# A fused two-layer graph kernel on 8 cores: early jumps, another order of the first loads, a late bias, later weight steps, and a join that changes its place

## The chip, the cores and the metric

The kernel runs on the 8 cores of one Trainium2 chip, without any exchange between them: each computes its own 416 output rows. The metric is the time of the slowest core on the device, in microseconds (us). The span of a profile goes from the first to the last instruction of the slowest core.

## The reference, cut to what matters

```python
h = jnp.maximum(_layernorm(x), 0.0)          # x: 3327 x 512
x = x + (adj @ (h @ weight) + bias)          # adj: 3327 x 3327, L0
h = jnp.maximum(_layernorm(x), 0.0)
x = x + attention(h, adj, pairs, Wq, bq, Wk, bk)
```

The attention of the second layer scores only pairs of nodes for which `adj` is exactly 1, and puts a fixed score on the diagonal. If no element of `adj` is 1, each row attends to itself alone, and the second layer's term is h itself. The kernel counts the ones; with these inputs there are none, and the long general path is skipped. So what runs is x1 = x + adj @ h @ weight + bias and out = x1 + relu(layernorm(x1)).

## The kernel before, in words

Each core has all of x and its own 416 columns of adj transposed (`adjT`), both in 26 tiles of 128 rows (T = 26). It computes G = h^T adj^T first and G @ weight afterwards. For precision, every f32 operand is split in two halves of f16 (`_hi`, `_lo`), and three products of them are summed.

**The loop over tiles.** For tile t, VectorE takes the statistics of x (`x_spread`, `x_variance`), POOL makes rstd and nmr (minus mean times rstd) of them, ScalarE makes a_hi of adjT (`adj_high`), h (`make_h`, into PSUM) and h_hi (`h_high`), and VectorE h_lo (`h_low`) and a_lo (`adj_low`). TensorE then runs 12 matmuls of 128 x 416, L599, L600 and L603. From tile 4 on, adjT is loaded and split two tiles at a time. The halves lie in rings of 8 tiles (RING), VectorE's statistics run 2 tiles ahead (LEAD). Tile 0 is treated apart: POOL scales its variance, VectorE makes `first_h`, and VectorE and ScalarE each make half of its h_hi. Ahead of it TensorE runs 18 warm-up matmuls and two that open the banks of block 2. POOL first makes `same_row`, by a memset and seven selections (L313), and only then waits for the first variance.

POOL also prepares the weights, in four slices: scale in place (w_raw, L332), w_hi (L337), w_lo (L342), each at the tile that SCALE_STEPS, HIGH_STEPS and LOW_STEPS name, behind that tile's nmr. It adds the bias to the own rows of x (L346) behind tile 25. ScalarE counts ones in single tiles of adjT at even tiles from 8 on (`count_ones`).

**Loads.** SP issues all loads in the order of need, except half (64 partitions) of x 0, x 1 and adjT 0, which ScalarE issues. The 1 MB of weights and the bias, one row copied to 128 partitions, come behind load 8 of adjT (tiles 12 and 13).

**The rows.** Own rows are three full blocks (0, 1, 2) and one of 32 rows (LAST), which is spread over four groups of 32 partitions; its statistics are joined across the groups by a small matmul with `same_row` (`parts_joined`). ScalarE makes g_hi, VectorE g_lo; TensorE makes block 0, LAST, block 1 and block 2. Block 2's banks are seeded with x1 by ScalarE (`seeded`) and its statistics are taken from PSUM. For each block VectorE takes the statistics, POOL rstd and nmr, ScalarE the rectified h2 (`rectified`), VectorE the sum, and SP or ScalarE store it. Two long counts of ones (12 and 6 tiles) lie between on ScalarE.

**Blocks of the program.** `own_rows` writes the tile work of each engine in the first program block and `finish_rows` the rest in the block `rows_end`, which lies behind the code of the general path. Each engine jumps there once (TensorE's product work stays ahead of its jump). ScalarE's first act there is a tiny Copy to `first_of_rows`.

Of the kernel before, what the change touches and what calls it, by code (L numbers as in the profile page):

```python
# [9 lines left out]
F32 = mybir.dt.float32  # L10
# [54 lines left out]
SCALE_STEPS = [11, 14, 17, 20]  # L65
HIGH_STEPS = [12, 15, 18, 21]
LOW_STEPS = [13, 16, 19, 22]
# [8 lines left out]
def gnn_kernel(nc, dram):  # L76
    with ExitStack() as ctx:
# [20 lines left out]
        finish_rows = own_rows(nc, dram, own, psum, stored, flag_made, ctx)  # L98
        for engine in engines:
            engine.br("rows_end")  # L100
# [24 lines left out]
        nc.switch_bb("rows_end")  # L125
        finish_rows()
# [11 lines left out]
def own_rows(nc, dram, own, psum, stored, flag_made, ctx):  # L138

    with ExitStack() as buffers:  # L140
# [46 lines left out]
        first_of_rows = sb("first_of_rows", [P, 1], F32)  # L187
# [64 lines left out]
        def load_half(engine, tensor, name, t, half, landed):  # L252
            of = slice(half * P // 2, (half + 1) * P // 2)
            engine.dma_start(tensor[of, t, :], dram[name][of, t, :]).then_inc(landed, 16)  # L254
# [10 lines left out]
        def load_adj(g):  # L265
            first, n = A_LOADS[g]
            nc.sync.dma_start(adjT[:, first:first + n, :], dram["adjT_own"][:, first:first + n, :]  # L267
                              ).then_inc(adj_in[g], 16)

        def x_landed(engine, t):  # L270
            engine.wait_ge(x_in[X_LOAD_OF[t]], 16 if t > 1 else 32)

        def adj_landed(engine, g):
            engine.wait_ge(adj_in[g], 16 if g > 0 else 32)

        def sync_loads(sp):
            first_loads(sp, 0)
            loaded = 2
            for g, (t, n) in enumerate(A_LOADS[1:], 1):
# [27 lines left out]

        def pool_tiles(pool):
            nc.gpsimd.memset(minus_half[:], -0.5).then_inc(half_made, 1)
# [40 lines left out]
        def pool_rows(pool):  # L350
# [29 lines left out]
        def act_tiles(act):  # L380
# [4 lines left out]
            def adj_high(s):  # L385
                t, n = A_STEPS[s]
                ring_free(t + n - 1)
                for g in range(A_LOAD_OF[t], A_LOAD_OF[t + n - 1] + 1):
                    adj_landed(act, g)
# [17 lines left out]
            first_loads(act, 1)  # L407
# [13 lines left out]
        def act_rows(act):  # L421

            nc.scalar.activation(first_of_rows[:], minus_limit[:], ACT.Copy)
# [4 lines left out]

            act.wait_ge(bias_added, LAST)
            act.wait_ge(banks_opened, 1)  # L430
            for cols, product in products[LAST - 1]:
                ins = nc.scalar.activation(product, x1[:, LAST - 1, cols], ACT.Copy, scale=PRODUCT_SCALE)
            ins.then_inc(seeded, 1)
# [7 lines left out]
            count_ones(act, LATE_COUNTS[0])  # L441
            rectified(0)
# [3 lines left out]
            store_block(act, 2, HALF_COLS[1], 2)  # L446

        def dve_tiles(dve):
# [769 lines left out]
```

## Time and profile before

| what | value |
| --- | --- |
| median of 3 runs | 87.2 us (86.93 to 87.33) |
| profiled execution: time, span of its slowest core | 87.82 us, 86.4 us |
| spans of the 8 cores | 86.4, 86.0, 84.6, 86.0, 85.4, 86.2, 85.4, 85.6 us |
| busy, share of the span | TensorE 83%, VectorE 72%, ScalarE 73%, POOL 55% |
| SP's first seven issues of loads, core 0 | from 1.05 to 4.96 us |
| warm-up matmuls end, core 0 | 8.54 us |
| one w_lo slice on POOL | 1157 ns |
| bias additions to x1 on POOL | 62.33 to 66.83 us |
| VectorE first adds a product | 71.77 us |
| TensorE on block 2 | 76.29 to 79.07 us |

Times within the profile are counted from the start of the span. Differences found there are carried over to the median, since one execution is about 0.6 us above it. A core whose engines wait less doesn't end earlier unless the wait lay on the chain that sets the end.

### The profile page before, as it was taken

To read this page: it belongs to the slowest core of one execution; us is meant where nothing else is said; L and a number is where in the kernel's file an instruction comes from. 1 tells how busy PE (TensorE), PEld (TensorE's weight loads), DVE (VectorE), ACT (ScalarE), POOL (GpSimd) and SP (SyncE) were. 2 spreads that over 40 slices of the span, in tenths; PEclk is the share of its full clock that TensorE was granted. 3 is DMA by queue.
4 is the path that set the end of the run, shared out by engine and by line. 5 is a ranking of instruction groups with operands and counts; after the bars stand their busy time and mean duration, and the time that the engine had idled before them with its cause. 6 is when DMAs were issued, how large, how long until landed. Compare 5 with 4: busy or idle time off the path is not lost.

```text
span 86.4 us, 1745 instructions; the slowest of 8 cores (84.6 to 86.4 us)
## 1 busy us (share of the span) xinstructions
PE 71.9 (83%) x432; PEld 37.6 (44%) x432; DVE 62.6 (72%) x136; ACT 63.1 (73%) x100; POOL 47.2 (55%) x88
## 2 busy tenths in 40 slices
PE   1999198999999999989699999999999599596000
PEld 1333145555555555445255555555555245274000
DVE  3146699899999999665999899799863186588440
ACT  0420379978999997597997999998990999993510
POOL 4522745463645635899199898698699100323400
PEclk9999999999999999999999999999999999999955
DMA  0788999999999989999999940000000000012160
GB/s 0 211 105 216 267 298 343 320 319 303 347 313 329 332 179 128 298 334 322 352 299 326 319 163 3 0 8 0 0 4 11 8 8 0 4 48 81 30 222 28
DMA packets 6055, 14.85 MB, mean 172 GB/s; under 512 B 788, under 2 KB 1940, under 8 KB 5908
## 3 DMA queue, kind: packets, MB, share of 16 engines
q1 hardware_dynamic: 5652, 14.15, 55.3%
q10 hardware_dynamic: 384, 0.50, 2.1%
q14 instruction: 14, 0.11, 0.4%
q8 instruction: 5, 0.08, 0.4%
HBM read 13.80 MB, written 0.85 MB: 170 GB/s over the span
## 4 chain that ended last, share of the span: by engine, by line
PE 30%; DMA 25%; SPq 18%; ACT 10%; DVE 6%; issue 5%; POOL 1%; DVEq 0%; ACTq 0%; POOLq 0%
DMA adjT<-adjT_own 25%; PE psum L599 10%; PE psum L600 10%; SPq L263 10%; PE psum L603 10%; SPq L267 5%; ACT sign L376 5%; SPq L254 2%; DVE a_lo L461 2%; ACT g_hi L426 2%; ACT h_own L438 1%; ACT a_hi L391 1%; DVE block_spread L535 1%; DVE x_own L531 1%; DVE rows_out L541 1%
## 5 line engine op out<-in xcount | busy, mean ns | idle before, releaser
L599 PE MATMUL psum<-a_hi,h_hi 128*128 128x416 f16 x104 | 35.2, 339 | 3.6 <-DVE a_lo L461 2.7
L600 PE MATMUL psum<-a_lo,h_hi 128*128 128x416 f16 x104 | 35.2, 339 | 0.0
L325 POOL TENSOR_TENSOR rstd<-mv,minus_half 128x1 f32<-128x1 f32 x25 | 15.6, 626 | 13.2 <-DVE mv L455 13.2
L603 PE MATMUL psum<-a_hi,h_lo 128*128 128x416 f16 x104 | 22.4, 339 | 0.0
L398 ACT ACTIVATE psum<-x,nmr,rstd 128x512 f32<-128x512 f32 x25 | 19.4, 775 | 3.0 <-POOL nmr L327 2.9
L451 DVE BATCH_NORM_STATS2 bn<-x 128x6 f32<-128x512 f32 x26 | 17.8, 685 | 2.4 <-DMA x<-x_own 2.4
L467 DVE SCALAR_TENSOR_TENSOR h_lo<-psum,h_hi 128x512 f16<-128x512 f32 x25 | 17.1, 683 | 2.7 <-ACT h_hi L404 2.7
L404 ACT ACTIVATE h_hi<-psum 128x512 f16<-128x512 f32 x25 | 14.9, 597 | 2.3
L391 ACT ACTIVATE a_hi<-adjT 128x832 f16<-128x832 f32 (+1 forms) x15 | 12.0, 799 | 6.3 <-DMA adjT<-adjT_own 5.7
L599 PEld LDWEIGHTS psum<-a_hi,h_hi 128*128 128x128 f16 x104 | 10.1, 97 | 14.2 <-issue 6.7
L461 DVE SCALAR_TENSOR_TENSOR a_lo<-adjT,a_hi 128x832 f16<-128x832 f32 (+1 forms) x15 | 14.3, 951 | 1.8 <-ACT a_hi L391 1.5
L327 POOL TENSOR_SCALAR nmr<-mv,rstd 128x1 f32<-128x1 f32 x25 | 11.5, 460 | 4.3 <-POOL rstd L325 4.3
L603 PEld LDWEIGHTS psum<-a_hi,h_lo 128*128 128x128 f16 x104 | 10.0, 98 | 8.4 <-issue 0.7
L600 PEld LDWEIGHTS psum<-a_lo,h_hi 128*128 128x128 f16 x104 | 10.1, 98 | 7.2
L376 ACT ACTIVATE sign<-adjT,minus_limit 128x416 bf16<-128x416 f32 (+2 forms) x10 | 11.9, 1191 | 0.0
L354 POOL TENSOR_TENSOR rstd<-mv,minus_half 128x1 f32<-128x1 f32 x4 | 2.2, 550 | 10.4 <-DVE mv L526 9.4
L455 DVE BATCH_NORM_AGGREGATE mv<-bn 128x2 f32<-128x9 f32 x26 | 5.1, 196 | 3.5 <-DVE bn L451 1.0
L611 PE MATMUL psum<-zeros 128*128 128x512 f16 x18 | 6.3, 526 | 0.0
L649 PE MATMUL psum<-w_hi,g_hi 128*128 128x512 f16 (+1 forms) x16 | 4.9, 326 | 0.9 <-ACT g_hi L426 0.9
L650 PE MATMUL psum<-w_lo,g_hi 128*128 128x512 f16 (+1 forms) x16 | 4.9, 325 | 0.0
L342 POOL TENSOR_TENSOR w_lo<-w_raw,w_hi 128x512 f16<-128x512 f32 x4 | 4.6, 1157 | 0.0
L346 POOL TENSOR_TENSOR x_own<-x,bias 128x512 f32<-128x512 f32 x3 | 4.5, 1531 | 0.0
(70 smaller groups left out, 49.4 us busy)
## 6 DMA issues: line engine op xcount, KB each, us to landing
x<-x_own SPq DMA_DIRECT2D x9, 512.0 KB, 19.7
adjT<-adjT_own SPq DMA_DIRECT2D x11, 416.0 KB, 19.0
x<-x_own SPq DMA_DIRECT2D x6, 256.0 KB, 7.8
w_raw<-w SPq DMA_DIRECT2D x1, 1024.0 KB, 18.2
adjT<-adjT_own SPq DMA_DIRECT2D x3, 208.0 KB, 7.7
out<-rows_out SPq DMA_DIRECT2D x2, 256.0 KB, 3.4
x<-x_own SPq DMA_DIRECT2D x2, 128.0 KB, 4.1
x<-x_own ACTq DMA_DIRECT2D x2, 128.0 KB, 3.6
```

What stands on the lines that cost most here:

```text
L325: nc.gpsimd.tensor_tensor(rstd[:, of], mv[:, t, 1:2], minus_half[:], ALU.pow).then_inc(rstd_done, 1)
L327: nc.gpsimd.tensor_scalar(nmr[:, of], mv[:, t, 0:1], rstd[:, of], -1.0, ALU.mult, ALU.mult).then_inc(stat_done, 1)
L376: nc.scalar.activation(sign[:, 0:n, :], adjT[:, first:first + n, :], ACT.Sign, bias=minus_limit[:], accum_out=ones_seen[:, k:k + 1]).then_ ...
L391: nc.scalar.activation(a_hi[:, slot:slot + n, :], adjT[:, t:t + n, :], ACT.Copy, scale=ADJ_SCALE).then_inc(a_hi_made, 1)
L398: nc.scalar.activation(h32[t % H_RING], x[:, t, :], ACT.Relu, bias=nmr[:, t:t + 1], scale=rstd[:, t:t + 1]).then_inc(h_made, 1)
L404: nc.scalar.activation(h_hi[:, t % RING, :], h32[t % H_RING], ACT.Copy, scale=H_SCALE).then_inc(h_hi_made, 1)
L451: nc.vector.bn_stats(bn6[:, t, 0:6], x[:, t, :]).then_inc(spread_done, 1)
L461: nc.vector.scalar_tensor_tensor(out=a_lo[:, slot:slot + n, :], in0=adjT[:, t:t + n, :], scalar=ADJ_SCALE, in1=a_hi[:, slot:slot + n, :], ...
L467: nc.vector.scalar_tensor_tensor(out=h_lo[:, t % RING, :], in0=h32[t % H_RING], scalar=H_SCALE, in1=h_hi[:, t % RING, :], op0=ALU.mult, op ...
L599: nc.tensor.matmul(g_acc[c], hi, a_hi[:, t % RING, :], start=(t == 0), stop=False)
L600: nc.tensor.matmul(g_acc[c], hi, a_lo[:, t % RING, :], start=False, stop=False)
L603: return nc.tensor.matmul(g_acc[c], h_lo[:, t % RING, c * P:(c + 1) * P], a_hi[:, t % RING, :], start=False, stop=(t == T - 1))
```

## The change

- The first program block now holds only the first loads and some memsets. All tile work and the row work stand together in `rows_start`, behind the general path, to which every engine jumps near its start. The tiny Copy at the head of ScalarE's row work is gone.
- x 0 comes in two halves of columns, both from SP; x 1 to 3 and adjT 1 and 2 whole, from SP ahead of its jump; adjT 0 whole, from ScalarE.
- POOL's `same_row` lies behind its jump. VectorE makes a_lo of tile 0 ahead of `first_h`.
- The weights stay where they were among the loads, the bias is loaded behind the last adjT. Weight steps start at tile 14, not 11.
- ScalarE counts 12 tiles of ones ahead of the seed of block 2. TensorE makes the join behind block 1. VectorE takes the joined variance behind that of block 1, and the first half of block 2's statistics ahead of LAST's h2. POOL makes LAST's rstd behind block 1's rstd and nmr.

```diff
-SCALE_STEPS = [11, 14, 17, 20]
-HIGH_STEPS = [12, 15, 18, 21]
-LOW_STEPS = [13, 16, 19, 22]
+SCALE_STEPS = [14, 17, 20, 23]
+HIGH_STEPS = [15, 18, 21, 24]
+LOW_STEPS = [16, 19, 22, 25]
...
-            engine.br("rows_end")
+            engine.br("rows_start")
...
-        def first_loads(engine, half):
-            load_half(engine, x, "x_own", 0, half, x_in[0])
-            load_half(engine, x, "x_own", 1, half, x_in[1])
-            load_half(engine, adjT, "adjT_own", 0, half, adj_in[0])
+        def load_first_x(engine, half):
+            cols = HALF_COLS[half]
+            engine.dma_start(x[:, 0, cols], dram["x_own"][:, 0, cols]).then_inc(x_in[0], 16)
...
+        def sync_first(sp):
+            load_first_x(sp, 0)
+            load_first_x(sp, 1)
+            load_x(1)
+            load_x(2)
+            load_adj(1)
+            load_x(3)
+            load_adj(2)
...
                 if g == WEIGHT_LOAD:
                     sp.dma_start(w_raw[:], dram["w0"]).then_inc(w_in, 16)
-                    sp.dma_start(bias[:], dram["b0"].rearrange("(a d) -> a d", a=1).broadcast_to([P, D])
-                                 ).then_inc(bias_in, 16)
+            sp.dma_start(bias[:], dram["b0"].rearrange("(a d) -> a d", a=1).broadcast_to([P, D])
+                         ).then_inc(bias_in, 16)
...
+        def pool_first():
+            nc.gpsimd.memset(minus_half[:], -0.5).then_inc(half_made, 1)
+
         def pool_tiles(pool):
-            nc.gpsimd.memset(minus_half[:], -0.5).then_inc(half_made, 1)
             nc.gpsimd.memset(same_row[:], 0.0).then_inc(same_row_made, 1)
...
             block_scale(0)
             block_bias(0)
+            block_scale(1)
+            block_bias(1)
             block_scale(LAST)
-            for b in range(1, LAST):
-                block_scale(b)
-                block_bias(b)
+            block_scale(2)
+            block_bias(2)
...
-            nc.scalar.activation(first_of_rows[:], minus_limit[:], ACT.Copy)
             for c in range(C):
                 act.wait_ge(g_done, c + 1)
...
+            count_ones(act, LATE_COUNTS[0])
             act.wait_ge(bias_added, LAST)
             act.wait_ge(banks_opened, 1)
             for cols, product in products[LAST - 1]:
                 ins = nc.scalar.activation(product, x1[:, LAST - 1, cols], ACT.Copy, scale=PRODUCT_SCALE)
             ins.then_inc(seeded, 1)
...
-            count_ones(act, LATE_COUNTS[0])
             rectified(0)
...
             x_variance(0)
+            adj_low(0)
             dve.wait_ge(rstd_done, 1)
...
             x_spread(1)
             x_variance(1)
-            adj_low(0)
...
-            dve.wait_ge(parts_joined, 1)
-            nc.vector.bn_aggr(mv[:, T + LAST, :], spread_acc).then_inc(block_var[LAST], 1)
             add_rows(0)
 
             add_product(1)
             linked(x1_spread(1))
             block_variance(1)
+            dve.wait_ge(parts_joined, 1)
+            nc.vector.bn_aggr(mv[:, T + LAST, :], spread_acc).then_inc(block_var[LAST], 1)
+
+            dve.wait_ge(product_done[2], 1)
+            nc.vector.bn_stats(block_spread[:, 2, 0:6], products[2][0][1])
 
             s = T + LAST
             dve.wait_ge(block_rstd[LAST], 1)
...
-            dve.wait_ge(product_done[2], 1)
-            nc.vector.bn_stats(block_spread[:, 2, 0:6], products[2][0][1])
             dve.wait_ge(product_done[2], 2)
...
-            for k in range(C - 1):
+            for k in range(C):
                 high(1, 0, k)
+            for k in range(C):
+                mm = low(1, 0, k)
+            mm.then_inc(product_done[1], 1)
+
             pe.wait_ge(same_row_made, 2 * PARTS)
             pe.wait_ge(parts_spread, 1)
             nc.tensor.matmul(spread_acc, same_row[:], spread_parts[:], start=True, stop=True).then_inc(parts_joined, 1)
-            high(1, 0, C - 1)
-            for k in range(C):
-                mm = low(1, 0, k)
-            mm.then_inc(product_done[1], 1)
...
-        sync_loads(nc.sync)
-        pool_tiles(nc.gpsimd)
-        act_tiles(nc.scalar)
-        dve_tiles(nc.vector)
-        pe_products(nc.tensor)
-        pe_rows(nc.tensor)
-
-        def finish_rows():
+        sync_first(nc.sync)
+        pool_first()
+        load_adj(0, nc.scalar)
+        dve_first(nc.vector)
+
+        def all_rows():
+            sync_loads(nc.sync)
+            pool_tiles(nc.gpsimd)
+            act_tiles(nc.scalar)
+            dve_tiles(nc.vector)
+            pe_products(nc.tensor)
+            pe_rows(nc.tensor)
             sync_stores(nc.sync)
```

## Rows read from the trace of the kernel before

**Rows 1.** Timeline of TensorE, core 0: start us, us, what [idle before <-releaser]
```profile
13.21 0.34 PE L599 MATMUL psum<-a_hi,h_hi 128*128 128x416 f16 x1 [0.42 <-ACT h_hi L404]
...
37.09 0.34 PE L599 MATMUL psum<-a_hi,h_hi 128*128 128x416 f16 x1 [0.50 <-ACT h_hi L404]
...
42.16 0.34 PE L599 MATMUL psum<-a_hi,h_hi 128*128 128x416 f16 x1 [0.69 <-DVE a_lo L461]
```

**Rows 2.** Stretches of core 0: us, then PE, PEld, DVE, ACT, POOL busy, PEclk, DMA share, GB/s
```profile
28.00:30.00 2.00, 2.00 (x13) 1.14 (x12) 1.90 (x5) 1.91 (x4) 1.08 (x3) 1.00 1.05 329
32.00:34.00 2.00, 2.00 (x14) 1.12 (x12) 1.90 (x5) 1.91 (x3) 0.71 (x2) 1.00 1.00 109
44.00:68.00 24.00, 23.98 (x135) 12.54 (x133) 18.72 (x34) 20.15 (x34) 20.31 (x29) 1.00 0.29 92
0.00:10.50 10.50, 6.66 (x20) 2.50 (x21) 4.39 (x24) 2.34 (x4) 4.49 (x17) 1.00 0.68 154
```

**Rows 3.** Timeline of core 0, POOL and ScalarE around the first weight step
```profile
33.29 0.63 POOL L332 TENSOR_SCALAR w_raw<-w_raw 128x512 f32<-128x512 f32 x1 [2.04 <-DMA w_raw<-w]
...
35.47 0.78 ACT L398 ACTIVATE psum<-x,nmr,rstd 128x512 f32<-128x512 f32 x1 [1.41 <-POOL nmr L327]
```

**Rows 4.** Timeline of TensorE, core 4, tile 12
```profile
37.78 0.34 PE L599 MATMUL psum<-a_hi,h_hi 128*128 128x416 f16 x1 [1.87 <-ACT h_hi L404]
```

**Rows 5.** DMA issues: tile, queue, count, KB each, median us to landing
```profile
bias<-b SPq DMA_DIRECT2D x1, 256.0 KB, 20.1
```

**Rows 6.** Timeline of core 0, ScalarE and TensorE at the loop's end
```profile
64.22 0.60 ACT L404 ACTIVATE h_hi<-psum 128x512 f16<-128x512 f32 x1
...
66.41 1.57 PE L603 MATMUL psum<-a_hi,h_lo 128*128 128x416 f16 x8
...
66.87 1.28 ACT L423 ACT_TABLE_LOAD   x1 [2.05 <-issue]
...
68.27 1.73 ACT L426 ACTIVATE g_hi<-psum 128x416 f16<-128x416 f32 x4
```

**Rows 7.** DMA queues of core 0 from 65 to 66 us: packets, MB, share
```profile
q14 instruction: 2, 0.02, 6.3%
```

**Rows 8.** Timeline of core 0, the head: POOL, VectorE and ScalarE
```profile
4.40 0.29 POOL L313 TENSOR_SCALAR_AFFINE_SELECT same_row<-same_row 128x128 f32<-128x128 f32 x1 [0.19 <-POOL same_row L313]
...
6.08 0.19 POOL L318 TENSOR_SCALAR first_var<-mv 128x1 f32<-128x1 f32 x1 [1.39 <-DVE mv L455]
...
7.08 0.55 DVE L493 TENSOR_SCALAR first_h<-x,mv,rstd 128x512 f32<-128x512 f32 x1 [1.18 <-POOL rstd L321]
...
9.01 0.55 ACT L391 ACTIVATE a_hi<-adjT 128x416 f16<-128x416 f32 x1 [4.22 <-DMA adjT<-adjT_own]
...
9.67 0.59 DVE L461 SCALAR_TENSOR_TENSOR a_lo<-adjT,a_hi 128x416 f16<-128x416 f32 x1 [0.74 <-ACT a_hi L391]
...
10.78 0.69 DVE L451 BATCH_NORM_STATS2 bn<-x 128x6 f32<-128x512 f32 x1
```

**Rows 9.** Timeline of core 0, the relay behind the loop
```profile
74.91 0.82 ACT L438 ACTIVATE h_own<-x_own,nmr,rstd 128x512 f32<-128x512 f32 x1
...
78.15 0.20 DVE L526 BATCH_NORM_AGGREGATE mv<-block_spread 128x2 f32<-128x9 f32 x1
...
78.27 0.34 DVE L578 TENSOR_SCALAR h_last<-x_last,mv,rstd 128x128 f32<-128x128 f32 x1
...
78.49 0.55 POOL L354 TENSOR_TENSOR rstd<-mv,minus_half 128x1 f32<-128x1 f32 x1 [2.25 <-DVE mv L526]
...
78.92 0.42 DVE L584 BATCH_NORM_STATS2 block_spread<-psum 128x6 f32<-128x256 f32 x1
...
79.21 0.27 POOL L359 TENSOR_SCALAR nmr<-mv,rstd 128x1 f32<-128x1 f32 x1 [0.17 <-POOL rstd L354]
79.26 0.42 DVE L586 BATCH_NORM_STATS2 block_spread<-psum 128x6 f32<-128x256 f32 x1
...
79.78 0.22 DVE L526 BATCH_NORM_AGGREGATE mv<-block_spread 128x2 f32<-128x15 f32 x1
```

More of the change, by code:

```diff
@@ L97, in gnn_kernel @@
         engines = (nc.sync, nc.gpsimd, nc.scalar, nc.vector, nc.tensor)
-        finish_rows = own_rows(nc, dram, own, psum, stored, flag_made, ctx)
+        all_rows = own_rows(nc, dram, own, psum, stored, flag_made, ctx)
         for engine in engines:
-            engine.br("rows_end")
+            engine.br("rows_start")
         with nc.body("general_path"):
@@ L263, in load_x, with load_adj @@
             nc.sync.dma_start(x[:, first:first + n, :], dram["x_own"][:, first:first + n, :]).then_inc(x_in[g], 16)
-        def load_adj(g):
+        def load_adj(g, engine=nc.sync):
             first, n = A_LOADS[g]
-            nc.sync.dma_start(adjT[:, first:first + n, :], dram["adjT_own"][:, first:first + n, :]
-                              ).then_inc(adj_in[g], 16)
+            engine.dma_start(adjT[:, first:first + n, :], dram["adjT_own"][:, first:first + n, :]
+                             ).then_inc(adj_in[g], 16)
         def x_landed(engine, t):
-            engine.wait_ge(x_in[X_LOAD_OF[t]], 16 if t > 1 else 32)
-        def adj_landed(engine, g):
-            engine.wait_ge(adj_in[g], 16 if g > 0 else 32)
+            engine.wait_ge(x_in[X_LOAD_OF[t]], 16 if t > 0 else 32)
+        def sync_first(sp):
[6 more added lines that the diff above has]
+            load_adj(2)
         def sync_loads(sp):
-            first_loads(sp, 0)
-            loaded = 2
-            for g, (t, n) in enumerate(A_LOADS[1:], 1):
+            loaded = 4
+            for g, (t, n) in enumerate(A_LOADS[3:], 3):
                 while loaded < len(X_LOADS) and X_LOADS[loaded][0] <= t + n:
@@ L427, in act_rows @@
                                      scale=G_SCALE / (ADJ_SCALE * H_SCALE)).then_inc(g_hi_made, 1)
[L429 to L433, printed above, removed]
             def rectified(b):
@@ L441, in act_rows @@
             count_ones(act, LATE_COUNTS[0])
+            act.wait_ge(bias_added, LAST)
+            act.wait_ge(banks_opened, 1)
+            for cols, product in products[LAST - 1]:
+                ins = nc.scalar.activation(product, x1[:, LAST - 1, cols], ACT.Copy, scale=PRODUCT_SCALE)
+            ins.then_inc(seeded, 1)
             rectified(0)
@@ L446, in act_rows, with dve_first @@
             store_block(act, 2, HALF_COLS[1], 2)
+        def dve_first(dve):
+            nc.vector.memset(zeros[:], 0.0).then_inc(zeros_made, 1)
+            nc.vector.memset(ones[:], 1.0)
+            nc.vector.memset(minus_limit[:], 2.0 ** -24 - 1.0).then_inc(constants, 1)
+            nc.vector.memset(bn6[:, :, 6:8], 0.0)
+            nc.vector.memset(bn6[:, :, 8:9], EPS * D).then_inc(eps_set, 1)
+            nc.vector.memset(own_part[:], 0.0)
+            nc.vector.memset(spread_parts[:, PARTS * 6:PARTS * 6 + 2], 0.0)
+            nc.vector.memset(spread_parts[:, PARTS * 6 + 2:], EPS * D / PARTS)
+            nc.vector.memset(block_spread[:], 0.0).then_inc(part_zeroed, 1)
+            dve.wait_ge(part_zeroed, 1)
+            for b in range(LAST):
+                at = 6 * len(products[b]) + 2
+                nc.vector.memset(block_spread[:, b, at:at + 1],
+                                 EPS * D * (PRODUCT_SCALE ** 2 if b == LAST - 1 else 1))
+            for q in range(PARTS):
+                ins = nc.vector.memset(own_part[part(q)[0], q, :], 1.0)
+            ins.then_inc(parts_set, 1)
         def dve_tiles(dve):
@@ L709, in finish_rows @@
             dve_rows(nc.vector)
-        return finish_rows
+        return all_rows
 def all_keys(nc, dram, psum, h2_all, kT):
```

28 lines of the change are left out of this document (3 added, 25 removed).

## The prediction

> **What bounds the kernel.** I read the page first, then the cores, then the waits of TensorE, then ScalarE, POOL and VectorE in order of time. TensorE bounds the loop over the 26 row tiles. On core 0 tile 1 starts at 13.21 us, tile 12 at 37.09, tile 14 at 42.16 [rows 1]. Take off the wait of 0.50 us ahead of tile 12, and 11 tiles take 23.38 us, 2.125 us each, without a pause. From 44 to 68 us TensorE is busy 23.98 of 24.00 us, while VectorE has 18.72, ScalarE 20.15 and POOL 20.31 [rows 2]: these three could go faster and don't need to. So the loop ends when its first tile begins, plus its stalls, plus a fixed 55 us. Two stalls remain in its middle, 0.50 and 0.69 us [rows 1].
>
> Behind the loop nothing is bound by one engine. The last h_lo matmuls start at 66.41 us, and from there a relay of ScalarE, TensorE, VectorE and POOL runs for the three full row blocks and the last small one. What the change does must be read separately in three places: head, middle, relay.
>
> **Middle: the weights and the bias.** POOL stands from about 31.2 us for the weights' transfer and starts the first scaling only at 33.29 after 2.04 us. The rstd and nmr of the next tile are queued behind it, so ScalarE waits 1.41 us for nmr and starts at 35.47, and TensorE gets its h_hi 0.50 us late at 37.09 [rows 1, 3]. On core 4 the same wait costs TensorE 1.87 us [rows 4]. After, the first scaling stands at tile 14, which POOL does three tiles (3 x 2.125 = 6.4 us) later, at about 37.6 us. The weights were there at 33.29. Cover: 4 us. The stall goes: 0.50 us.
>
> The second stall (0.69 us, VectorE's a_lo of tiles 14 and 15) comes from a late adjT load. Its load was issued behind weights and bias. The 128-fold copy of the one bias row took 20.1 us from issue to landing, and while it was due the DMA engines were busy all the time (share 1.00), but moved 109 GB/s at 32 to 34 us instead of the 329 at 28 to 30 [rows 2, 5]. A stretch of 2 us at a third of the rate loses about 1.3 us of transfer. With the bias last this comes behind every tile's load, where only POOL's bias additions behind tile 25 wait for it. So adjT of tile 14 should land over 1 us earlier, and the 0.69 us go as well. Bounds: 0 if another transfer makes that hole, 0.69 otherwise; I take 0.69, since the hole lies just where the bias was due. Sum of the middle: 0.50 + 0.69 = 1.19 us, and up to 1.87 on a core like core 4.
>
> The weight steps come three tiles later, so the last w_lo (1.16 us of POOL, in the table above) now stands between tile 25's nmr and the bias additions. They are 1.16 us later for it and 1.2 us earlier for the stalls, so they end where they did, by the table at 66.8 us, and VectorE first adds a product at 71.8, or 1.2 + 1.3 us earlier after the change: 2.5 us of cover remain. Cost 0; if that cover were gone, VectorE and all behind it would be late by what is missing. In the loop POOL has 3.7 us in 24 to spare [rows 2], so the steps fit at the later tiles as well.
>
> **Head: the jumps.** Until now each engine jumps once, behind the loop. What it costs is seen on ScalarE alone: h_hi of tile 25 starts at 64.22 and takes 0.60, the next instruction comes at 66.87, after 2.05 us in which it waits for nothing [rows 6]. In that microsecond two packets of the instruction queue are moved [rows 7]. The Trainium skill says the same mechanism in "Runtime: NRT & Kernel Launch", section "Instruction fetch mechanics": a taken branch fetches its target by DMA unless that lies in the window of two pages already held. By that rule, an engine with a short general path between jump and target would pay nothing. That is a rival below. The sum goes by 2.05 us for each engine.
>
> After, all five jump within the first 5 us. TensorE jumps at once, so its 20 warm-up matmuls end up to 2 us later than at 8.5 us (table). That is still near the time at which tile 0 can go, and tile 1 sets the pace: cost 0, and 0.3 at the other end. SP jumps behind seven issues, at about 5.0 us. By then it had issued the same tiles before, in as many issues (x 0 to 3, adjT 0 to 2). Up to 10.5 us the DMA engines moved only 154 GB/s [rows 2], 1.6 MB, and just these loads are 1.65 MB; so a gap of 2 us in issuing lies beside transfers that are still queued. Cost 0, up to 1 us if the queue runs dry.
>
> POOL is the one that matters. Its memset and seven selections for same_row end at 4.69 and it then stood 1.39 us until 6.08 for the first variance [rows 8]. These eight instructions now lie behind its jump: they end at 4.69 + 2.05 = 6.74, so the first rstd and with it first_h is 0.7 us late, at 7.8 in place of 7.08. In return adj_low(0) goes ahead of first_h. Before, ScalarE could start a_hi(0) only at 9.01 (4.22 us waiting for adjT), and VectorE waited for it between x_variance(1) and h_low(0). adjT 0 is now issued first and alone on ScalarE's queue, over 1 us earlier, and a_lo falls in VectorE's wait for rstd. From first_h to the bn_stats of tile 2 VectorE took 10.78 - 7.08 = 3.70 us; without the 0.74 us wait and the 0.5 us that a_lo kept the next step off (0.59 less an overlap) it is 2.45, so that comes at 10.25, 0.5 us earlier [rows 8]. But tile 1 also needs a_hi(1), whose adjT is issued at the same place behind the same bytes; on core 0 it landed close to its use. So tile 1 starts between 0 and 0.5 us earlier: I take 0.2. An earlier tile 0 alone brings nothing, for TensorE then waits longer for tile 1.
>
> **Relay: what the missing jump and table load give.** ScalarE's jump (2.05 us) and its second table load (1.28 us) stood ahead of g_hi, which starts at 68.27. The first column group is complete after the second of the eight matmuls from 66.41: 66.41 + 0.18 + 0.34 = 66.93. So g_hi can start at 67.0, 1.27 us earlier [rows 6]. Seed and count change places on ScalarE, but both still precede rectified(0), so that moves from 74.91 to 73.64, and VectorE's variance of block 1 from 78.15 to 76.88 [rows 9].
>
> Here the new order takes it back. Before, the joined variance of the last block had been handed to POOL long ago, and VectorE went on with h2_last at 78.27, 0.12 us after the start of that variance. After, POOL first does scale and bias of block 1, and only then the scale of the last block. In numbers: block 1's scale starts 0.34 us after the variance (78.49 - 78.15), at 77.22; nmr starts 0.72 later and takes 0.27, to 78.21; the last block's scale takes 0.55, to 78.76; the hand-over to VectorE 0.14 (78.49 less 78.15 and 0.20): h2_last at 78.90 in place of 78.27, 0.63 us late. The first bn_stats of block 2 has been moved into this wait, which saves its slot of 0.34 (79.26 - 78.92). The variance of block 2 thus comes at 79.78 + 0.63 - 0.34 = 80.07, 0.3 us later than before, with the loop's end unchanged [rows 9]. All that follows to the last store hangs on it. TensorE isn't in this: its block 2 needs the seed, which is ready when rectified(0) starts (73.6), and then the 2.8 us that it took (table): it ends about 76.5 us, well ahead. So of 1.27 us nothing is left and 0.3 is paid: VectorE idles over 1 us for POOL.
>
> **Sum.** -0.2 (head) - 1.19 (middle) + 0.3 (relay) = -1.1 us. The profiled execution has a span of 86.4 us and a time of 87.82, so 1.4 lie around the span; it should become 85.3 and 86.7. That execution is 0.6 above the median of the runs, 87.2; the median should become 86.1.
>
> **Rivals.**
> (a) A wait on loads takes the weights' place: SP's gap leaves DMA idle, tiles 3 to 6 land later and ScalarE waits for adjT, as it already does in the head [rows 8]. For: the load is only just in time there. Against: 1.65 MB queued at the jump. It gives back 0.8 us: 86.9. Chance 0.20.
> (b) Slower: the fetch at the head costs more than behind the loop, as it has to share the engines with loads (DMA share 0.68 up to 10.5 us, against near 0 at 65 us). POOL decides: each microsecond above 2.05 delays first_h and all tiles by one. From 3.2 us on the gain is gone; at 4 us the time is 86.1 + 2.0 = 88.1. For: packets share 16 engines. Against: a fetch is one or two packets. Chance 0.14.
> (c) Jumps at the head are free on POOL, by the rule above: same_row stays hidden, first_h comes at 7.08. What adjT allows is then 0.5 us more: 85.6. Against: the one jump that can be read, ScalarE's, leaps over the same general path and did pay. POOL's lay in a long wait, so no row here shows it. Chance 0.10.
> (d) The relay keeps its gain: VectorE gets the last block's rstd without idling. Then 1.27 + 0.3 come on top: 84.5. Against: three POOL instructions in fixed order. Chance 0.08.
> The forecast has 0.48, with a range of its own from 85.5 to 86.6.
>
> **How the numbers follow.** A change below 0.5% (0.4 us) can't be told from none here. Faster: forecast, (c), (d) = 0.66. Same: (a) 0.20. Slower: (b) 0.14. The range for 8 in 10 takes in (a) and (c) and cuts most of (b) and (d): 85.1 to 87.3.
>
> **What would show it.** Right: one table load on ScalarE; no wait of POOL for w_raw and no pause of TensorE between tiles 2 and 25; POOL's first variance step near 6.8 us; g_hi within 0.1 us of its group's matmuls; then VectorE idle over 1 us ahead of h2_last, waiting for POOL; block 2's variance some 13.7 us behind the start of the last h_lo matmuls (now 79.78 - 66.41 = 13.37). Wrong: gaps of 3 us or more at the head's jumps, new waits for x or adjT before tile 8, TensorE still stopping at tile 12 or 14, or h2_last right behind block 1's variance.

## The result and the profile after

The changed kernel takes 90.56 us (median of 4 runs, 90.39 to 91.34) against 87.27 us for the kernel before (4 runs, 86.93 to 88.02). The ratio is 1.038 with a 95% interval of 1.029 to 1.047: slower by 3.3 us. The prediction said 86.1 us and faster. Its range ended at 87.3. On all 8 cores some executions fall into a second, slower state: a median in this document is over all executions, a ratio compares only the fast ones, and the profiles of e2, e7 and e9 below are of slower ones.

The profiled execution took 90.39 us, with a span of 89.3 on its slowest core, core 1. Tile, window and relay rows of the changed kernel below are core 1's unless a core is named; "before" is the slowest core there, core 0. The page of the changed kernel, in 40 slices of 2.2 us, shows two marks that the page before has nowhere: an almost empty DMA slice in the head, and a dip of the granted clock later.

```profile
PE   0039997996299999999999999999999999992000
PEclk9999999999859999999999999999999999999955
DMA  0899519889999999999999970000000000003043
GB/s 6 184 230 229 147 38 302 144 252 332 350 315 335 329 330 340 345 337 333 313 331 313 276 129 9 0 0 0 0 7 0 0 0 0 11 0 117 0 147 117
```

The empty slice is at 11 us (digit 1, 38 GB/s), TensorE's pause (digit 2) at 22 to 24, the clock's dip just behind it. The timeline of SP says where the first comes from (start, length, then the operation):

```profile
2.44 2.23 SPq L257 DMA_DIRECT2D x<-x_own  x1
5.36 1.24 SPq L257 DMA_DIRECT2D x<-x_own  x1
6.64 0.43 SPq L261 DMA_DIRECT2D adjT<-adjT_own  x1
11.70 0.33 SPq L257 DMA_DIRECT2D x<-x_own  x1
```

Between the end of its seventh issue, 7.07 us, and the next, SP does nothing for 4.6 us: this is its jump. On the other seven cores the gap is 4.3 to 6.0 us. The seven issues took longer too: one of them lasted 2.23 us, and they ended at 5.6 to 7.9 us over the cores, where they end near 4.3 in kernels in which no other engine jumps early (e2 and e3 below). Within the gap, from 7 to 12 us, four packets of the two instruction queues are moved (queue: packets, MB, share of 16 engines' stretch):

```profile
q14 instruction: 3, 0.02, 2.5%
q8 instruction: 1, 0.02, 1.3%
```

The windows of the same core (as in [rows 2]) show what the queue does meanwhile:

```profile
8.00:10.00 2.00, 2.00 (x6) 0.73 (x5) 1.04 (x4) 0.34 (x1) 1.00 (x2) 1.00 0.77 184
10.00:12.00 2.00, 2.00 (x10) 0.88 (x9) 1.79 (x5) 0.86 (x2) 0.11 (x1) 1.00 0.17 63
12.00:14.00 2.00, 2.00 (x13) 1.08 (x12) 1.90 (x5) 0.65 (x1) 1.62 (x3) 1.00 0.48 138
24.00:26.00 2.00, 1.98 (x6) 0.86 (x7) 1.79 (x6) 1.91 (x4) 0.81 (x2) 0.50 1.03 316
```

The DMA engines run dry: share 0.77, then 0.17, and between 11 and 12 us nothing at all is moved. The loads lost there are missed ten microseconds later. The timeline at tile 4, ScalarE's split of adjT and TensorE's first matmul, with the wait and what ended it in brackets:

```profile
21.62 0.90 ACT L393 ACTIVATE a_hi<-adjT 128x832 f16<-128x832 f32 x1 [3.19 <-DMA adjT<-adjT_own]
24.02 0.50 PE L600 MATMUL psum<-a_hi,h_hi 128*128 128x416 f16 x1 [2.56 <-ACT h_hi L406]
27.68 0.34 PE L600 MATMUL psum<-a_hi,h_hi 128*128 128x416 f16 x1
```

ScalarE waits 3.19 us for adjT of tile 4, TensorE stops for 2.56. The stop follows SP: on core 6, where the next load is issued first of all (10.26 us), TensorE never stops and the span is 84.7 us; on the others SP issues again at 11.1 to 13.0 us and the longest stop is 1.5 to 2.6 us. On core 1 the granted clock behind the pause is 0.50, the lower of its two levels (1.2 GHz), and the same matmuls take 0.50 to 0.55 us in place of 0.34. Tile 4 lasts from 24.02 to 27.68, 3.66 us against 2.11 for each later tile: 1.55 us more. The chain of waits of this execution has the same story in two of its pieces:

```profile
7.16 4.54 issue
13.49 8.04 DMA adjT<-adjT_own
```

The other engines' jumps are dear too. Rows of the head, core 1, that answer to [rows 8]; the wait in brackets ends by "issue" where nothing in the profile ended it, which here is the jump:

```profile
4.19 0.20 POOL L311 MEMSET same_row<- 128x128 f32 x1 [3.03 <-issue]
5.98 0.58 PE L609 MATMUL psum<-zeros 128*128 128x256 f16 x2 [5.98 <-issue]
6.40 1.28 ACT L410 ACT_TABLE_LOAD   x1 [6.40 <-issue]
7.47 0.69 DVE L469 BATCH_NORM_STATS2 bn<-x 128x6 f32<-128x512 f32 x1 [4.94 <-DMA x<-x_own]
8.65 0.44 POOL L319 TENSOR_SCALAR first_var<-mv 128x1 f32<-128x1 f32 x1 [0.86 <-DVE mv L473]
9.90 0.55 DVE L494 TENSOR_SCALAR first_h<-x,mv,rstd 128x512 f32<-128x512 f32 x1 [0.86 <-POOL rstd L322]
14.97 0.34 PE L600 MATMUL psum<-a_hi,h_hi 128*128 128x416 f16 x1 [0.57 <-ACT h_hi L406]
```

POOL pays 3.03 us, and it is VectorE's first statistics that are late: they start at 5.8 to 7.5 us over the cores, before at 4.5 to 5.2. On cores 0, 3 and 6 this start is put down to "issue" after 4.0 to 4.8 us, so there x 0 had landed and VectorE was still in its jump. On the other five, core 1 among them, it is x 0 itself that lands late, although it was issued at 1.06 us as before. first_h starts at 9.90 (7.08 before), tile 1 at 14.97 (13.21 before; core by core, tile 1 comes 1.15 to 2.86 us later). The warm-up matmuls end at 12.3 us, but tile 1 waits for ScalarE's h_hi, so on this core they don't set it.

The relay, answering to [rows 6, 9]:

```profile
70.59 1.57 PE L604 MATMUL psum<-a_hi,h_lo 128*128 128x416 f16 x8
71.20 1.75 ACT L426 ACTIVATE g_hi<-psum 128x416 f16<-128x416 f32 x4 [5.16 <-PE psum L604]
81.02 0.20 DVE L526 BATCH_NORM_AGGREGATE mv<-block_spread 128x2 f32<-128x9 f32 x1
82.96 0.35 DVE L581 TENSOR_SCALAR h_last<-x_last,mv,rstd 128x128 f32<-128x128 f32 x1 [1.28 <-POOL rstd L355]
84.15 0.22 DVE L526 BATCH_NORM_AGGREGATE mv<-block_spread 128x2 f32<-128x15 f32 x1
85.02 2.36 SPq L296 DMA_DIRECT2D out<-rows_out  x2
87.51 0.36 ACTq L296 DMA_DIRECT2D out<-rows_out  x1
```

The last issue before the change, core 0:

```profile
83.04 0.36 ACTq L297 DMA_DIRECT2D out<-rows_out  x1
```

Up to the last issue the relay does what was worked out: g_hi 0.61 us behind the last h_lo matmuls (0.59 predicted), with the second table load gone, VectorE idle 1.28 us for POOL, block 2's variance at 84.15 - 70.59 = 13.56 (13.66 predicted, 13.37 before). But the span then ends 1.8 us behind the start of ScalarE's last issue, where it took 3.36 before (83.04 to 86.4).

**The sum of the two spans.** The last h_lo matmuls start at 70.59 against 66.41, 4.18 us later: +1.76 until tile 1, +2.56 for the stop, +1.55 for the clock, and the rest of the loop -1.69. From there to the end it is 18.71 against 19.99 us, -1.28. Together +2.9: 86.4 to 89.3. (These are the slowest cores of two executions, 1 and 0; the medians differ by 3.3 us.)

### The profile page after: what moved, and what is told of

Same layout as the page of the kernel before. It is cut to its first block, busy times and chain, and to the rows that moved or that the text cites. A ratio compares the mean times of both kernels' runs of the same rounds, so it can differ in the third digit from the quotient of the medians.

```text
span 89.3 us, 1741 instructions; the slowest of 8 cores (84.7 to 89.3 us)
## 1 busy us (share of the span) xinstructions
PE 72.1 (81%) x432; PEld 38.9 (43%) x432; DVE 61.6 (69%) x136; ACT 61.2 (68%) x98; POOL 46.3 (52%) x88
## 4 chain that ended last, share of the span: by engine, by line
PE 53%; issue 10%; ACT 10%; DMA 9%; SPq 8%; DVE 4%; POOL 3%; DVEq 0%; ACTq 0%; POOLq 0%
PE psum L600 18%; PE psum L601 18%; PE psum L604 16%; DMA adjT<-adjT_own 9%; SPq L257 6%; ACT sign L378 5%; POOL rstd L355 2%; SPq L261 2%; ACT h_own L432 2%; ACT g_hi L426 1%; SPq L253 1%; ACT psum L400 1%; DVE block_spread L535 1%; DVE x_own L531 1%; ACT h_hi L406 1%
## 5 line engine op out<-in xcount | busy, mean ns | idle before, releaser
L600 PE MATMUL psum<-a_hi,h_hi 128*128 128x416 f16 x104 | 36.1, 347 | 3.1 <-ACT h_hi L406 3.1
L601 PE MATMUL psum<-a_lo,h_hi 128*128 128x416 f16 x104 | 36.1, 347 | 0.0
L326 POOL TENSOR_TENSOR rstd<-mv,minus_half 128x1 f32<-128x1 f32 x25 | 14.3, 572 | 16.0 <-DVE mv L473 16.0
L479 DVE SCALAR_TENSOR_TENSOR a_lo<-adjT,a_hi 128x832 f16<-128x832 f32 (+1 forms) x15 | 13.7, 911 | 3.6 <-ACT a_hi L393 3.0
L600 PEld LDWEIGHTS psum<-a_hi,h_hi 128*128 128x128 f16 x104 | 10.3, 99 | 12.3 <-issue 4.5
L328 POOL TENSOR_SCALAR nmr<-mv,rstd 128x1 f32<-128x1 f32 x25 | 12.3, 492 | 4.3 <-POOL rstd L326 4.3
L393 ACT ACTIVATE a_hi<-adjT 128x832 f16<-128x832 f32 (+1 forms) x15 | 11.9, 795 | 3.2 <-DMA adjT<-adjT_own 3.2
L378 ACT ACTIVATE sign<-adjT,minus_limit 128x416 bf16<-128x416 f32 (+2 forms) x10 | 11.9, 1190 | 0.0
L355 POOL TENSOR_TENSOR rstd<-mv,minus_half 128x1 f32<-128x1 f32 x4 | 2.5, 620 | 12.4 <-DVE mv L526 12.4
L550 DVE SCALAR_TENSOR_TENSOR g_lo<-psum,g_hi 128x416 f16<-128x416 f32 x4 | 2.1, 583 | 5.0 <-ACT g_hi L426 5.0
L609 PE MATMUL psum<-zeros 128*128 128x256 f16 x2 | 0.6, 394 | 6.0 <-issue 6.0
L426 ACT ACTIVATE g_hi<-psum 128x416 f16<-128x416 f32 x4 | 1.7, 522 | 5.2 <-PE psum L604 5.2
```

The lines of the kernel that those rows point to most:

```text
L326: nc.gpsimd.tensor_tensor(rstd[:, of], mv[:, t, 1:2], minus_half[:], ALU.pow).then_inc(rstd_done, 1)
L328: nc.gpsimd.tensor_scalar(nmr[:, of], mv[:, t, 0:1], rstd[:, of], -1.0, ALU.mult, ALU.mult).then_inc(stat_done, 1)
L378: nc.scalar.activation(sign[:, 0:n, :], adjT[:, first:first + n, :], ACT.Sign, bias=minus_limit[:], accum_out=ones_seen[:, k:k + 1]).then_ ...
L393: nc.scalar.activation(a_hi[:, slot:slot + n, :], adjT[:, t:t + n, :], ACT.Copy, scale=ADJ_SCALE).then_inc(a_hi_made, 1)
L479: nc.vector.scalar_tensor_tensor(out=a_lo[:, slot:slot + n, :], in0=adjT[:, t:t + n, :], scalar=ADJ_SCALE, in1=a_hi[:, slot:slot + n, :], ...
L600: nc.tensor.matmul(g_acc[c], hi, a_hi[:, t % RING, :], start=(t == 0), stop=False)
```

## The experiments

Four sets, each on one chip beside the kernel before: e1, e2, e3 and e5; e4, e6, e7 and e8; e9, e10 and e11; e12. "Ratio" is to the kernel before on the same chip, with its 95% interval. Between sets only the ratios can be compared.

| kernel | us | ratio |
| --- | --- | --- |
| e1: after, SP issues all loads ahead of its jump | 86.46 | 0.997 (0.992 to 1.001) |
| e2: after, only SP jumps early | 90.90 | 1.043 (1.033 to 1.052) |
| e3: after, all jumps late | 85.61 | 0.986 (0.979 to 0.992) |
| e5: before, all jumps early | 89.78 | 1.033 (1.026 to 1.040) |
| e4: after, only ScalarE jumps early | 85.88 | 0.987 (0.982 to 0.993) |
| e6: e3 with the old join and row order | 85.04 | 0.979 (0.974 to 0.983) |
| e7: e4 with the old join | 85.28 | 0.980 (0.975 to 0.984) |
| e8: e6 with the old first loads | 85.06 | 0.974 (0.968 to 0.979) |
| e9: after, SP jumps behind 22 issues | 86.43 | 0.989 (0.984 to 0.994) |
| e10: before, bias last | 85.98 | 0.989 (0.984 to 0.994) |
| e11: before, weight steps from tile 14 | 86.37 | 0.989 (0.984 to 0.994) |
| e12: after, SP jumps ahead of its first load | 88.96 | 1.023 (1.016 to 1.031) |

### Whose jump is it?

**e1.** SP's loads all stay in the first block.

```diff
         dve_first(nc.vector)
+        sync_loads(nc.sync)
 
         def all_rows():
-            sync_loads(nc.sync)
             pool_tiles(nc.gpsimd)
```

> The changed kernel, but SP issues all its loads ahead of its jump; the other four engines still jump at the head. Theory SP (the 4.6 us in which SP issues nothing drain the DMA queue, tiles 4 to 7 land late, TensorE stops 1.5 to 2.6 us near tile 5 and its clock falls): the stop near tile 5 and the low clock behind it go, 86.0 to 87.0 us. Rival, the other engines (POOL, TensorE, ScalarE and VectorE come 3 to 6 us late out of their jumps and tile 1 starts 1.8 us later): most of the loss stays, 89 us or more.

86.46 us. One line moved takes the ratio from 1.038 to 0.997, about 3.6 us. The windows of core 1 show the hole filled:

```profile
10.00:12.00 2.00, 2.00 (x11) 0.96 (x10) 1.79 (x6) 0.85 (x2) 0.45 (x1) 1.00 1.02 296
24.00:26.00 2.00, 2.00 (x13) 1.12 (x12) 1.90 (x5) 1.60 (x4) 0.91 (x3) 1.00 0.99 350
```

Share 1.02 in place of 0.17, and at 24 us TensorE busy 2.00 of 2.00 at full clock. The other four jumps still cost: tile 1 starts between 13.6 and 15.3 us, with all jumps late (e3) between 12.0 and 13.0.

**e2.** The opposite: only SP jumps early.

```diff
+        pool_tiles(nc.gpsimd)
+        act_tiles(nc.scalar)
+        dve_tiles(nc.vector)
+        pe_products(nc.tensor)
+        pe_rows(nc.tensor)
         def all_rows():
             sync_loads(nc.sync)
-            pool_tiles(nc.gpsimd)
...
```

> The changed kernel, but only SP jumps at the head; POOL, ScalarE, VectorE and TensorE do their tile work ahead of a late jump, as before. Theory SP: the tiles start early but wait for the same late loads, so 89.5 to 90.5 us. Rival, the other engines: the head is quick again, 86 to 87 us.

90.9 us, as slow as the full change: SP's jump alone explains the loss. SP's gap was 5.9 to 7.2 us, although no other engine jumped beside it, and TensorE stopped for 1.9 to 2.8 us ahead of tile 4, at 22 to 24 us, on four cores also for 1.0 to 1.4 us just before.

**e3.** The same with SP's loads ahead too: no early jump, everything else as in the change.

> The changed kernel with all five jumps behind the tile work, as before, and ScalarE's tiny Copy back; the first loads, the late bias, the later weight steps and the order behind the loop stay changed. Theory that the jumps alone cost: no hole at the head, no stops at tiles 12 and 14 (-1.2), but g_hi again behind jump and table load and the longer wait for POOL (up to +1.3): 86.0 to 87.3 us. Rival, the new split of the first loads costs at the head: first_h later than 8 us with no jump ahead of it, 88 us or more.

85.61 us, 1.4% below the kernel before. So all other parts of the change together are a gain, and the jumps turned it round. The new split of the first loads costs next to nothing at the head: VectorE gets x 0 at 4.5 to 5.5 us, before at 4.5 to 5.2.

**e5.** The jumps alone, in the kernel before.

```diff
-            engine.br("rows_end")
+            engine.br("rows_start")
...
-        nc.switch_bb("rows_end")
-        finish_rows()
+        nc.switch_bb("rows_start")
+        all_rows()
```

> The kernel before with the early jumps alone: first loads in halves of partitions from SP and ScalarE, bias behind the weights, weight steps from tile 11, order behind the loop as before. Theory that the jumps alone cost: 90 to 91 us, with SP's gap over 4 us. Rival, the loss is shared by the first loads: under 89 us.

89.78 us, 3.3% slower, a little less than the 90 to 91 expected. SP's gaps are 4.1 to 5.8 us, and ScalarE's table load comes at 7.7 to 10.2 us, behind its jump.

**e4 and e7.** Only ScalarE jumps early, with the new join and row order (e4) and the old (e7; the seed stays behind the long count, unlike in e6). This keeps what the change meant to win, the jump and the second table load ahead of g_hi.

```diff
+        sync_loads(nc.sync)
+        pool_tiles(nc.gpsimd)
+        dve_tiles(nc.vector)
+        pe_products(nc.tensor)
+        pe_rows(nc.tensor)
         def all_rows():
             act_tiles(nc.scalar)
```

> The kernel with all jumps late (first loads, late bias, late weight steps and the new order behind the loop as changed), but ScalarE alone jumps at the head. Theory: its fetch ends before adjT 0 is split, and behind the loop g_hi comes 0.6 us behind the start of the last h_lo matmuls instead of 1.0: 0.3 to 0.4 us less than the 85.6 with all jumps late. Rival: ScalarE is the engine that makes tile 1 late at the head, about 86.5.

> ScalarE alone jumps at the head, join and POOL's and VectorE's order as before, the seed behind the long count as changed; the rest as changed. Theory: both gains add up, about 84.0 us. Rival, with g_hi earlier another engine ends the relay: no less than the kernel with all jumps late and the old order.

0.987 against e3's 0.986, and 0.980 against e6's 0.979: neither expected gain came. The table load starts at 5.5 to 6.2 us in place of 1.84, x 0 lands at 5.3 to 6.3 in place of 4.5 to 5.5 although SP's issues are where they were, and tile 1 starts at 13.1 to 13.9 in e4, in place of 12.0 to 13.0. In the relay e4 has block 2's variance 13.53 us behind the last matmuls' start, e3 13.5 to 13.9. So the head loses at least what the relay gains. How ScalarE's fetch makes x 0 late no run shows.

### How long is a fetch, and what covers it?

**e9.** SP keeps its early jump, but behind 22 issues, up to and with the weights.

```diff
         sync_first(nc.sync)
+        sync_loads(nc.sync, range(3, 9))
...
         def all_rows():
-            sync_loads(nc.sync)
+            sync_loads(nc.sync, range(9, len(A_LOADS)))
```

> The changed kernel in full, all five engines jumping at the head, but SP jumps behind 24 issues in place of 7 (up to adjT of tiles 12 and 13 and the weights). Theory (the fetch is only dear because the seven loads queued at the jump last less long than it takes): SP still issues nothing for 4 us or more, but there are megabytes in the queue, no stop near tile 5, and the time is that of the kernel in which SP keeps its loads ahead of the jump, 86 to 87 us. Rival, a jump of SP among loads costs wherever it stands: the stop moves to tiles 14 to 16, 88 us or more.

86.43 us, 1.1% faster than before (the expectation counts 24 issues; there are 22). The timeline of SP on core 1, then two windows inside the gap:

```profile
15.77 0.78 SPq L289 DMA_DIRECT2D w_raw<-w  x1
22.23 0.33 SPq L257 DMA_DIRECT2D x<-x_own  x1
```

```profile
18.00:20.00 2.00, 2.00 (x13) 1.08 (x11) 1.90 (x4) 1.91 (x4) 1.07 (x2) 1.00 1.03 353
20.00:22.00 2.00, 2.00 (x13) 1.13 (x12) 1.90 (x5) 1.66 (x4) 0.91 (x3) 1.00 1.00 323
```

SP stands still for 5.7 us (5.6 to 6.5 over the cores), longer than in the changed kernel, and it costs nothing that can be seen, for the queue holds enough: share 1.00 and more, and on no core does TensorE pause between tile 1 and the end of the loop. Not the jump but the short queue ahead of it is what hurts.

**e12.** The other end: SP jumps before it has issued anything.

```diff
-        sync_first(nc.sync)
         pool_first()
...
         def all_rows():
+            sync_first(nc.sync)
             sync_loads(nc.sync)
```

> The changed kernel, all engines jumping at the head, but SP jumps ahead of its first load, when nothing but adjT 0 is in flight. Theory (the fetch shares the DMA engines with the loads, and that makes it 4.6 to 6.5 us long in place of 2): SP issues its first load at 3 to 4 us, from then on without a gap; x 0 comes 2 to 3 us late, so about 88 us, below the 90.6 of the changed kernel. Rival, SP's fetch takes 5 us or more even without loads: first load at 6 us or later, 91 us or more.

88.96 us, 1 us above what was expected. The first two issues and the first statistics on core 1:

```profile
3.74 3.52 SPq L253 DMA_DIRECT2D x<-x_own  x2
9.82 0.69 DVE L469 BATCH_NORM_STATS2 bn<-x 128x6 f32<-128x512 f32 x1 [7.29 <-DMA x<-x_own]
```

SP's first issue starts at 3.55 to 4.07 us instead of 1.05, 2.5 to 3.0 us later and with next to nothing in flight. But its first two issues then last 2.9 to 3.8 us over the cores, where they took 0.86 in the changed kernel, so x 1 is issued 4.7 to 5.5 us later than there. The first statistics come at 9.6 to 10.2 and tile 1 at 17.0 to 17.6 on all cores. No gap follows, and the loop takes 51.34 us on seven of the eight cores, its length without any stop. So the expected short jump is there only up to the first issue. Whether the slow issues behind it belong to the fetch no run shows, and with it stays open whether loads in flight are what makes a fetch at the head long. For ScalarE the jump took 4.0 to 4.8 us at the head beside loads (e4, from the issue of adjT 0 to the table load) and 1.9 to 2.2 us behind the loop.

### The middle

**e10 and e11.** The two edits, each alone in the kernel before.

```diff
-                    sp.dma_start(bias[:], dram["b0"].rearrange("(a d) -> a d", a=1).broadcast_to([P, D])
-                                 ).then_inc(bias_in, 16)
+            sp.dma_start(bias[:], dram["b0"].rearrange("(a d) -> a d", a=1).broadcast_to([P, D])
+                         ).then_inc(bias_in, 16)
```

> The kernel before, with the bias loaded last as the only edit. Theory (the copied bias row slows the loads around it, the weights too): the low transfer rate at 32 to 34 us is gone, the weights land about 1 us earlier, POOL's wait of 2 us shrinks and adjT of tile 14 is in time; 0.7 to 1.5 us less than before. Rival, only the weight steps matter: no more than 0.4 us.

```diff
-SCALE_STEPS = [11, 14, 17, 20]
+SCALE_STEPS = [14, 17, 20, 23]
...
```

> The kernel before, with the weight steps from tile 14 on as the only edit. Theory: POOL's wait for the weights and the stop at tile 12 go, but adjT of tile 14 still comes behind the bias: 0.5 to 1.5 us less than before. Rival, the bias is all of it: no change.

Each gives 1.1%. Windows of core 1, one of e10, then two of e11:

```profile
30.00:32.00 2.00, 2.00 (x13) 1.14 (x12) 1.90 (x4) 1.91 (x5) 0.79 (x1) 1.00 0.96 326
```

```profile
30.00:32.00 2.00, 2.00 (x13) 1.14 (x12) 1.79 (x6) 1.91 (x5) 0.81 (x2) 1.00 0.60 124
32.00:34.00 2.00, 2.00 (x13) 1.09 (x12) 1.96 (x3) 1.91 (x4) 1.47 (x2) 1.00 0.87 239
```

With the bias last the hole in the rate is gone (326 against 124 GB/s), but POOL still waits for the weights, and TensorE stops for 0.4 to 1.3 us near tile 12 on seven cores. With later steps the hole stays and POOL's wait is gone. The waits of POOL (line, releaser: total, times, longest) in e10, core 1:

```profile
POOL w_raw L332 <- DMA w_raw<-w: 2.2, 1, 2.2
```

e11 has no such line. TensorE's stop there is at tile 14, 0.2 to 0.8 us on most cores.

**e8.** Both together, with everything else as before: the old head, the old join, late jumps.

> The kernel before with two edits alone: bias loaded last and weight steps from tile 14. Theory (the two stops at tiles 12 and 14 were worth 1.2 us and go): 85.3 to 85.7 against 86.75 before. Rival, what made the all-late kernel quick is the new split of the first loads: no more than 0.4 us less than before.

85.06 us (85.3 to 85.7 expected), ratio 0.974, which is 2.3 us below the kernel before: with e6, from which it can't be told apart, the fastest of all. On no core does TensorE stop for more than 0.16 us between tile 1 and the end of the loop. On core 0 the last h_lo matmuls start at 63.72:

```profile
63.42 1.28 ACT L428 ACT_TABLE_LOAD   x1 [2.09 <-issue]
63.72 1.57 PE L608 MATMUL psum<-a_hi,h_lo 128*128 128x416 f16 x8
64.82 1.72 ACT L431 ACTIVATE g_hi<-psum 128x416 f16<-128x416 f32 x4
79.58 0.36 ACTq L300 DMA_DIRECT2D out<-rows_out  x1
```

Tile 1 started at 12.12, so the loop took 51.60 us; before it took 66.41 - 13.21 = 53.20. That tile 1 comes earlier here isn't the edits' doing: the head is the same, and over the cores tile 1 starts at 12.0 to 13.2 before and at 11.9 to 13.2 here. And the jump, still 2.09 us here, costs less where it is: without stalls ScalarE is further ahead of TensorE (its last h_hi ends 2.4 us before those matmuls start, before 1.6), so g_hi comes 1.10 us behind the last matmuls' start, not 1.86 as before. Of the 1.27 us that the early jump was to save here, 0.76 come without it. It takes both edits: e10 and e11 still have 1.76 and 1.83 us there.

### The relay and the first loads

**e6.** All jumps late; the join, the seed and POOL's order as before; first loads and middle as in the change.

```diff
+            count_ones(act, LATE_COUNTS[0])
             rectified(0)
...
+            dve.wait_ge(parts_joined, 1)
+            nc.vector.bn_aggr(mv[:, T + LAST, :], spread_acc).then_inc(block_var[LAST], 1)
             add_rows(0)
 
             add_product(1)
             linked(x1_spread(1))
             block_variance(1)
-            dve.wait_ge(parts_joined, 1)
...
```

> All jumps late, first loads, bias and weight steps as changed, but seed, join, POOL and VectorE in the order of before behind the loop. Theory (the new order puts POOL's scale and bias of block 1 ahead of the last block's scale, so VectorE idles 1.3 us): the variance of block 2 comes 12.5 us behind the start of the last h_lo matmuls, not 13.9, and the time falls by 1.0 to 1.3 us against 85.6, to about 84.4. Rival, the order is free: 85.6.

0.979 against e3's 0.986: by the ratios the new order costs 0.6 us, less than the 1.0 to 1.3 expected, and the two intervals overlap a little. e4 and e7, on one chip, differ by join and row order alone and say the same: 85.88 and 85.28 us. In core 0's timelines, first e3 and then e6:

```profile
63.96 1.57 PE L606 MATMUL psum<-a_hi,h_lo 128*128 128x416 f16 x8
77.83 0.22 DVE L528 BATCH_NORM_AGGREGATE mv<-block_spread 128x2 f32<-128x15 f32 x1
81.19 0.36 ACTq L297 DMA_DIRECT2D out<-rows_out  x1
```

```profile
63.60 1.57 PE L605 MATMUL psum<-a_hi,h_lo 128*128 128x416 f16 x8
76.01 0.23 DVE L528 BATCH_NORM_AGGREGATE mv<-block_spread 128x2 f32<-128x15 f32 x1
79.26 0.36 ACTq L297 DMA_DIRECT2D out<-rows_out  x1
```

The new order brings the variance 13.87 us behind the matmuls, the old 12.41: 1.46 us. Of this 0.9 comes back at the end, since the spans end 2.3 us behind the last issue in e3 (83.5) and 3.2 in e6 (82.5). In the new order block 1's store is issued 2.5 us ahead of the last store, in the old 1.8, so the last may share the queues less. That reading is argued from the order of the stores. It can't be the reason for the short end of the changed kernel. Rows of e5, core 1, where the span is 88.5 us:

```profile
71.18 1.57 PE L606 MATMUL psum<-a_hi,h_lo 128*128 128x416 f16 x8
83.42 0.22 DVE L529 BATCH_NORM_AGGREGATE mv<-block_spread 128x2 f32<-128x15 f32 x1
86.67 0.36 ACTq L299 DMA_DIRECT2D out<-rows_out  x1
```

e5 has the old order, with 1.8 us between the two stores, and ends 1.8 us behind the last issue all the same. What it shares with the changed kernel are the early jumps.

The first loads in their new split bring nothing: e6 has 0.979, e8, which differs from it by them and by a_lo of tile 0, 0.974, and their intervals overlap.

## Why the prediction was wrong, step by step

**SP's jump: the step that failed.** The prediction said "Cost 0, up to 1 us if the queue runs dry". It put 2.05 us of gap, from 5.0 us on, beside 1.65 MB queued at 154 GB/s. The rate was nearly right: 168 GB/s up to 10.5 us on core 1, and the queue ran dry near 11, as those numbers give. What was wrong is when SP would issue again: at 11.70, not at 7.05. 2.1 us of this are the seven issues, which ended at 7.07 beside the other jumps, and 2.6 us the gap, 4.6 in place of 2.05. A term was missing as well: the bytes of the load issued at 11.70 move only from about 13 us on. The 2.05 us were ScalarE's, read behind the loop, where no load was in flight; SP's gap among loads was 4.1 to 7.2 us in all the kernels (after, e2, e5, e9). The cost on core 1 was a 2.56 us stop and 1.55 us at the lower clock. e1 and e2 show it from both sides, e9 shows that the queue's depth decides. Rival (a) had the mechanism, with tiles 3 to 6 late, but gave it 0.8 us. The doubt that the fetch must share the engines with loads stood in rival (b), and was brought to POOL alone.

**The others' jumps.** Priced at 2.05 us each with "POOL is the one that matters". POOL's took 3.03 us, and on four cores it still waited for VectorE (as for 0.86 us above). VectorE's own jump, which the prediction doesn't cost, took 4.0 to 4.8 us on the cores where it can be read, and its cover was only the wait for x 0, which before ended at 4.91. On the five other cores x 0 itself came at 5.8 to 7.5 us, a delay for which the prediction has no term; it isn't the new split, for e3 has that and x 0 at 4.5 to 5.5. So first_h came at 9.90, not 7.8, and tile 1 1.76 us later, not 0.2 earlier. TensorE's warm-ups ended 3.75 us later, not up to 2, and on core 1 it cost nothing, as predicted. e1 has these jumps without SP's: 0.997, against 0.986 with all late, so they cost 1.1%, about 1 us.

**The skill's rule, rival (c).** The Trainium skill's "Runtime: NRT & Kernel Launch", section "Instruction fetch mechanics", says that a taken branch whose target lies outside the window already held forces a fetch by DMA before the engine goes on. The trace agrees: in the head of the changed kernel each engine stands at its jump, and nine instruction packets are moved on core 1 up to 12 us, where the kernel before moves none. That a jump over the short path might be free did not happen on any engine.

**Middle: mechanism right, size short.** Counted at -1.19 us. Both waits went; e10 and e11 show each edit's part, and that each leaves a stop that the other takes away. On core 0 e8's loop is 1.60 us shorter. The missing 0.4 is in the 2.125 us a tile that the prediction called "without a pause": free of small pauses a tile takes 2.11 us (behind the stop, the changed kernel's last four matmuls of a tile start at 29.09, 31.20, 33.31 and 35.42), and some 25 tiles make 0.4 us of the 0.015 between them. The measured gain of 2.3 us is larger still: other cores had up to 1.87 us of stall and were nearly as late as core 0, and the late jump got cheaper by itself (g_hi 0.6 to 1.1 us behind the last matmuls' start over the cores of e8, 1.6 to 1.9 before).

**Relay: right up to the last issue, and then not the whole.** Predicted +0.3, measured 16.92 - 16.63 = +0.29 from the last h_lo matmuls to the last issue. The two terms inside it are near as well. With the old order and early jumps (e5) block 2's variance stands 83.42 - 71.18 = 12.24 us behind the last matmuls' start, against 13.37 before: the jumps give 1.13 us (1.27 predicted). The new order makes 13.56 of it, 1.32 more (about 1.6 predicted). What lies behind the last issue was taken as unchanged; it shortened from 3.36 to 1.8 us, in e5 too, so to the end of the span the relay is 1.28 us shorter and not 0.3 longer. What in the early jumps shortens that end stays open.

**The sum.** Head: -0.2 predicted, +5.87 measured on the slowest cores (1.76, 2.56 and 1.55). Middle: -1.19, and -1.69 with the quicker tiles. Relay: +0.3, and -1.28 to the end of the span.

## What to carry to other kernels

The engine that issues the loads should not jump with a short queue behind it: count its gap at what was read at a like place (4 to 7 us among loads here, not the 2 us of a quiet place), and ask how many bytes at full rate cover it and the time until the next load's bytes move. A jump placed "where the engine has time" has to be checked on each engine against its own first need, and a late jump may get cheaper by itself when stalls ahead of it go. The cheap part of a mixed change can be its whole worth: here two moved items, the bias and the weight steps, give 2.3 us, and the rest of the change took more than it gave.

## What the runs showed of the hardware

- The length of a jump's stand was not one number: ScalarE's took 1.9 to 2.2 us behind the loads and 4.0 to 4.8 at the head beside them (e4), POOL's 2.5 to 3.3 in the changed kernel, SP's 4.1 to 7.2 with loads queued, and 2.5 to 3.0 ahead of its first load (e12), where those first two issues were slow as well. What makes it long was not separated.
- While a copy of one bias row to 128 partitions was due, the rate of all loads fell to 109 to 150 GB/s in the lowest window of 2 us of each core (kernel before, 30 to 34 us); with the copy behind the loads (e10) those windows have 315 to 356.
- A pause of TensorE of 2.56 us on core 1 was followed by the lower clock level (0.50 from 24 to 26 us), and so was one of 2.20 us on core 4. On cores 0, 2, 3, 5 and 7 pauses of 1.5 to 2.4 us, the longest on core 5, left it at 1.00.
